# Another order of each engine's work within one pair of heads of a Mamba mixer

## The diff under test

Each engine's list is put in another order within a pass; no operation is added or taken away. On TensorE the transposes of pair i-1 come behind the second projection piece, and the third and fourth spread and the chunk states come into the middle of the third piece. On ScalarE the second eviction follows the first, the relu pieces follow it, the square and the scaled copy of the gated output are parted and put later, `tap` of the second half comes ahead of `state_cast`, and the silu of the first half after the eviction of `z`. On VectorE the second gate multiplication comes behind two of the scalings, and the state recurrence ahead of the multiplication of `M`. One wait of `conv_silu` is on `s_Ye` in the place of `s_g`.

```diff
--- before.py
+++ after.py
@@ -553,26 +553,27 @@
                         outputs(i - 2, 1)
                     if i == 1:
                         table_transposes()
-                    if j < 32:
-                        x_transposes(j, 0)
                     if i < 32:
                         proj(f"x{i}", 1)
                     if j < 32:
-                        x_transposes(j, 1)
+                        x_transposes(j, 0)
                         spread(j, 0)
                         spread(j, 1)
-                    if i < 32:
-                        proj(f"x{i}", 2, lambda: spread(j, 2))
+                        x_transposes(j, 1)
+
+                    def middle():
+                        spread(j, 2)
                         spread(j, 3)
                         states(j)
+
+                    if i < 32:
+                        proj(f"x{i}", 2, middle)
                         proj(f"x{i}", 3, lambda: spread(j, 4))
                         spread(j, 5)
                         proj(f"z{i}", 2)
                         proj(f"z{i}", 3)
                     elif i == 32:
-                        spread(j, 2)
-                        spread(j, 3)
-                        states(j)
+                        middle()
                         spread(j, 4)
                         spread(j, 5)
                 tensor.wait_ge(s_ac, 33)
@@ -643,7 +644,7 @@
                     scalar.wait_ge(s_cv, taps[(k, hf)] + 1)
                     j = int(k[1:]) if k[0] == "x" else 0
                     if j >= 2 and hf == 0:
-                        scalar.wait_ge(s_g, 2 * (j - 1))
+                        scalar.wait_ge(s_Ye, 2 * (j - 1))
                         scalar.wait_ge(s_t1, j - 1)
                     scalar.activation(conv_out(k, hf), acc_half(k, hf), AF.Silu).then_inc(s_sl, 1)
 
@@ -680,10 +681,12 @@
                         scalar.wait_ge(s_Y, 2 * j)
                     scalar.activation(stb[:, :, :], ST[:, :, :], AF.Copy).then_inc(s_stb, 1)
 
-                def gate_out(j):
+                def gate_square(j):
                     scalar.wait_ge(s_g, 2 * j + 2)
                     scalar.wait_ge(s_ac, j + 1)
                     scalar.activation(g2[:, :], gf[:, :], AF.Square).then_inc(s_sq, 1)
+
+                def gate_out(j):
                     if j >= 2:
                         scalar.wait_ge(d_gw[j % 2], 16 * (j // 2))
                     scalar.activation(gw[j % 2][:, :], gf[:, :], AF.Copy,
@@ -738,34 +741,39 @@
                     j = i - 1
                     if i < 32:
                         evict(f"x{i}", 0)
-                    if i >= 2:
-                        gate_out(i - 2)
-                    if i < 32:
                         evict(f"x{i}", 1)
-                        tap(f"x{i}", 0)
                     if j < 32:
                         decay(j, 0)
                         decay(j, 1)
                     if i < 32:
+                        tap(f"x{i}", 0)
+                    if j < 32:
+                        decay(j, 2)
+                    if i >= 2:
+                        gate_square(i - 2)
+                    if j < 32:
+                        decay(j, 3)
+                    if i < 32:
                         evict(f"x{i}", 2)
                     if j < 32:
-                        decay(j, 2)
-                        decay(j, 3)
                         decay_exp(j)
+                        decay(j, 4)
                     if i < 32:
                         evict(f"x{i}", 3)
                     if j < 32:
-                        decay(j, 4)
                         decay(j, 5)
                     if i < 32:
-                        conv_silu(f"x{i}", 0)
+                        tap(f"x{i}", 1)
                     if j < 32:
                         state_cast(j)
                     if i < 32:
-                        tap(f"x{i}", 1)
                         evict(f"z{i}", 2)
+                    if i >= 2:
+                        gate_out(i - 2)
+                    if i < 32:
+                        conv_silu(f"x{i}", 0)
+                        evict(f"z{i}", 3)
                         conv_silu(f"x{i}", 1)
-                        evict(f"z{i}", 3)
                 scalar.wait_ge(s_rv, 1)
                 scalar.activation(rq[:, :], rv[:, :], AF.Sqrt).then_inc(s_rs, 1)
             B.scalar(act)
@@ -845,11 +853,15 @@
                         pYd[:, :], op0=ALU.mult, op1=ALU.add).then_inc(s_Ye, 1)
                     vector.wait_ge(s_v.h, a)
                     vector.wait_ge(s_Ye, 2 * j + hf + 1)
-                    step(vector.tensor_add(t2[hf][:, :], t2[hf][:, :], tE[hf][:, :]))
+                    return s_v.up(vector.tensor_add(t2[hf][:, :], t2[hf][:, :], tE[hf][:, :]))
+
+                def gate(j, hf, m):
+                    vector.wait_ge(s_v.h, m)
                     if hf == 0 and j >= 1:
                         vector.wait_ge(s_gw, j)
                     vector.wait_ge(s_qe, NQ[(f"z{j}", 2 + hf)] + 1)
-                    vector.tensor_mul(gf[:, sl], t2[hf][:, :], sz[j % 2][:, sl]).then_inc(s_g, 1)
+                    vector.tensor_mul(gf[:, 512 * hf:512 * hf + 512], t2[hf][:, :],
+                                      sz[j % 2][:, 512 * hf:512 * hf + 512]).then_inc(s_g, 1)
 
                 vector.memset(raw[0][:, 0:3], 0.0)
                 vector.memset(raw[1][:, 0:3], 0.0)
@@ -909,8 +921,8 @@
                 for i in range(1, 34):
                     j = i - 1
                     if i >= 2:
-                        y_steps(i - 2, 0)
-                        y_steps(i - 2, 1)
+                        gate(i - 2, 0, y_steps(i - 2, 0))
+                        m = y_steps(i - 2, 1)
                     if j < 32:
                         vector.wait_ge(s_t0, j + 1)
                         if j >= 1:
@@ -918,17 +930,20 @@
                         scaled(xddp, pT[0], ddT[:, 0:8, :], j).then_inc(s_e0, 1)
                         vector.wait_ge(s_t1, j + 1)
                         scaled(xdd, pT[1], ddT[:, 8:16, :], j).then_inc(s_e1, 1)
+                    if i >= 2:
+                        gate(i - 2, 1, m)
+                    if j < 32:
                         if j >= 1:
                             vector.wait_ge(s_Y, 2 * j)
                         scaled(xdt, pT[1], dtT, j).then_inc(s_e1, 1)
                     if i < 32:
                         conv(f"x{i}", 0)
                     if j < 32:
+                        state_steps(j)
                         vector.wait_ge(s_E, j + 1)
                         vector.tensor_mul(M[:, :, :], M[:, :, :],
                                           _bc(CBT[:, :, :].rearrange("p c t -> p (c t)"), 1, 2)
                                           ).then_inc(s_M, 1)
-                        state_steps(j)
                     if i < 32:
                         conv(f"x{i}", 1)
                 vector.wait_ge(s_rp, 1)
```

## What the kernel has to compute

```python
zxbcdt = hidden_states @ in_proj_w.T              # 2048 -> 8512
z, xBC, dt = ...                                  # 4096, 4352, 64
xBC = _causal_conv1d(xBC, conv_w, conv_b)         # 4 taps, then silu
x, Bm, Cm = ...                                   # 64 heads of 64; state 128
dt = softplus(dt + dt_bias)
Acs = cumsum(dt * A)                              # within a chunk
Yd = einsum('bcln,bcsn,bhcls,bcshp->bclhp', Cr, Br, exp(segsum(Adt)), xr * dt)
chunk_states = einsum('bcln,bhcl,bclhp->bchpn', Br, decay_states, xr * dt)
prev = scan over chunks: state * exp(Acs_last) + chunk_state
Yo = einsum('bcln,bchpn,bhcl->bclhp', Cr, prev, exp(Acs))
y = Yd + Yo + x * D
y = rmsnorm(y * silu(z)) * norm_w
x = hidden + y @ out_proj_w.T                     # then the experts
```

## Where the time went without the edit

| | before |
|---|---|
| time, median of 3 (lowest to highest) | 2830.8 us (2827.83 to 2847.45) |
| profiled execution, its own time | 2850.52 us |
| its span, slowest core (all cores) | 2847.9 us (2780.2 to 2847.9) |
| PE busy | 2153.7 us (76%) |
| DVE busy | 1067.5 us (37%) |
| ACT busy | 973.7 us (34%) |
| POOL busy | 527.1 us (19%) |
| mean granted TensorE clock, core 0 | 0.902 |

### One profiled run, no edit

The page is one execution under the profiler, slowest core; times in us unless marked ns, Lnnn a source line. Parts: engine busy times, 40 slices in busy tenths (PEclk is TensorE's granted clock), DMA queues, the critical chain, the costliest instruction groups (busy, mean ns, idle before and its releaser), DMA issues.

```text
span 2847.9 us, 35583 instructions; the slowest of 8 cores (2780.2 to 2847.9 us)
## 1 busy us (share of the span) xinstructions
PE 2153.7 (76%) x11962; PEld 1027.1 (36%) x11962; DVE 1067.5 (37%) x1992; ACT 973.7 (34%) x1612; POOL 527.1 (19%) x557
## 2 busy tenths in 40 slices
PE   2778888888888887399957967495737593797795
PEld 1334444344344443144423433142313241343342
DVE  4567667667666666222325211021101020121121
ACT  2556666666675676200110111021101020121121
POOL 0102111211211211100001212131212131232230
PEclk9889999999999999599979988697878797898897
DMA  7799998788788785977758699969999979949857
GB/s 188 150 116 126 129 121 114 109 114 114 107 115 115 106 114 81 179 130 117 210 193 176 153 200 194 203 151 200 189 203 188 193 161 199 193 89 188 187 94 157
DMA packets 113599, 432.07 MB, mean 152 GB/s; under 512 B 32320, under 2 KB 49088, under 8 KB 94080
## 3 DMA queue, kind: packets, MB, share of 16 engines
q0 software_dynamic: 91136, 363.50, 75.3%
q1 hardware_dynamic: 22288, 66.30, 7.3%
HBM read 1016.36 MB, written 156.31 MB: 412 GB/s over the span
## 4 chain that ended last, share of the span: by engine, by line
PE 29%; DMA 20%; another core or an unknown queue 5%; issue 2%; DVE 1%; POOL 0%; SPq 0%; DVEq 0%; ACT 0%; POOLq 0%; ACTq 0%
DMA PD<-wdn,g_wrb 17%; PE pgu L1346 11%; PE pd L1409 9%; PE pm L1051 8%; DMA out<-yb,idxS 2%; DMA xl_scr<-xn 1%; PE ptf L1371 1%; DVE yb L1518 1%; PE ph L1357 0%; DMA ynb<-yn_scr 0%; POOL out L1286 0%; PE pt L1037 0%; DVE xg L1673 0%; DVE yb L1516 0%
## 5 line engine op out<-in xcount | busy, mean ns | idle before, releaser
L429 PE MATMUL pq<-xln,wt 128*128 128x512 bf16 x3184 | 734.9, 383 | 18.7 <-ACT sz L622 16.7
L1346 PE MATMUL pgu<-PG,xTm 128*128 128x512 bf16 x2256 | 543.0, 389 | 59.9 <-DMA PG<-wgb,g_wrb 40.2
L1409 PE MATMUL pd<-PD,hTm 128*128 128x512 bf16 x1320 | 336.5, 411 | 296.7 <-DMA PD<-wdn,g_wrb 296.4
L429 PEld LDWEIGHTS pq<-xln,wt 128*128 128x128 bf16 x3184 | 303.1, 99 | 380.2 <-issue 56.2
L1507 DVE COPY hTm<-ph 128x256 bf16<-128x256 bf16 x165 | 48.2, 292 | 754.8 <-PE ph L1357 754.6
L1346 PEld LDWEIGHTS pgu<-PG,xTm 128*128 128x128 bf16 x2256 | 216.8, 100 | 297.5 <-issue 85.2
L1409 PEld LDWEIGHTS pd<-PD,hTm 128*128 128x128 bf16 x1320 | 132.3, 104 | 451.5 <-issue 338.5
L808 DVE SCALAR_TENSOR_TENSOR acc<-raw,cw,acc 128x1024 f32<-128x1024 bf16 x192 | 246.5, 1284 | 122.2 <-ACT acc L638 108.5
L1490 ACT ACTIVATE yb<-pd,wsel 128x1024 f32<-128x1024 f32 x47 | 52.4, 1114 | 541.5 <-PE pd L1409 541.5
L381 POOL TENSOR_TENSOR accq<-accq,g 128x1024 f32<-128x1024 f32 x32 | 75.1, 2346 | 808.6 <-ACT g L686 808.6
L1286 POOL DMA_INDIRECT out<-yb,g_rt x47 | 75.5, 1606 | 765.0 <-DVE yb L1518 320.2
(11 more groups left out here) (217 smaller groups left out, 2457.2 us busy)
## 6 DMA issues: line engine op xcount, KB each, us to landing
wc<-wga POOLq DMA_DIRECT2D x128, 512.0 KB, 23.1
wt<-w1p POOLq DMA_DIRECT2D x66, 512.0 KB, 19.8
xf<-xin SPq DMA_DIRECT2D x16, 1024.0 KB, 5.5
wc<-wsx POOLq DMA_DIRECT2D x18, 512.0 KB, 50.2
yn_scr<-gw SPq DMA_DIRECT2D x32, 256.0 KB, 2.2
ynb<-yn_scr SPq DMA_DIRECT2D x4, 2048.0 KB, 23.0
g_xln2f<-w2t POOLq DMA_DIRECT2D x8, 1024.0 KB, 27.3
xres<-xin SPq DMA_DIRECT2D x32, 256.0 KB, 5.6
```

The costliest lines, as they stand in the source:

```text
L429: mm = tensor.matmul(pq[q % 2][0:m, 0:b - a], w[:, kc, 0:m], xln[:, kc, a:b], start=(kc == 0), stop=(kc == KC - 1))
L1346: mm = tensor.matmul(pgu[(3 * i + j) % 2][:, :], src[:, kc, :], PG[P][:, j, 512 * kc:512 * kc + 512], start=(kc == 0), stop=(kc == KC - 1))
L1409: mm = tensor.matmul(pd[db // 2][:, (db % 2) * 512:(db % 2) * 512 + 512], hT[i % 2][:, kc, :], PD[P][:, kc, db * 512:db * 512 + 512], star ...
```

## A guess before measuring

The prediction took the order of the engines' lists to bound the mixer loop: 3.3 us a pass over 30 passes gives 99 us, taken as 95 us in all, so 2830.8 - 95 = 2736 us, range 2700 to 2795 us.

## Timing with the edit

New time over old: 0.955, so faster.

The changed kernel takes 2704.4 us (median of 4 runs) against 2832.0 us before, measured beside it: 127.6 us less. The ratio is 0.955 with a 95% interval of 0.9529 to 0.9572; one of the four runs, at 2837.7 us with the cores of one die at a granted clock of 0.82 to 0.83, is left out of it.

What follows compares the result with a forecast made beforehand.

Steps and rivals of the forecast that it cites:

- That order, and no engine's work, bound the loop: Mixer loop: no engine is full, TensorE busy 171 of 200 us; the order of the lists sets the pace.
- The three waits, 4.7 us a pass, can go: TensorE's stops in a mixer pass: 2.6 us for relu pieces, 1.5 us for VectorE, 0.6 us for z's eviction.
- I take 3.3 us a pass, over 30 passes 99 us: Mixer loop: gain counted out of the possible 4.7 us a pass, leaving room for loads and small new waits.
- an early part of the loop is then bound by its loads: Early mixer loop: a 26 us pass needs 128 GB/s, while full DMA engines moved 127 GB/s.
- The stages behind the mixer start earlier by as much: Behind the mixer loop: stages start earlier by the loop's gain and keep their length; 95 us taken in all.
- The rival, a lower clock for denser matmuls: Whole loop: TensorE granted 0.81, a 26 us pass becomes 32 us, about 2880 us; slower by over 1% had chance 0.04.
- the third spread's later place on TensorE: TensorE's list: third spread half a projection piece later, among the moves meant to remove up to 4.7 us a pass.

Runs made afterwards that it cites:

- the relu part: Kernel before with relu pieces right behind the second eviction, square, scaled copy and second gate multiplication later, TensorE's list unchanged: 2759.8 us, ratio 0.9736.

## Afterwards

### Why the prediction was right in its direction and short in its size

**The main cause.** The largest part of the gain comes from the order of ScalarE's list. Before, the relu pieces, which ScalarE makes from TensorE's first two decay spreads and which free a PSUM bank for the third, stood behind the square of the gated output, its scaled copy, an eviction and the first tap. The square itself waited 3.9 us a pass for VectorE's gate multiplication, and TensorE stopped 2.6 us in each of 31 passes. With only ScalarE's and VectorE's lists changed in this part, that wait fell from 80.4 to 1.0 us in all, the last projection of the loop came 68.6 us earlier, and the kernel took 0.9736 of its time (2759.8 us). The second part, tap of the second convolution half ahead of the state's cast and the state recurrence ahead of the multiplication of M, took the wait for VectorE from 47.6 to 7.5 us, brought the last projection 45.8 us earlier alone, and the kernel to 0.9815 (2787.6 us). TensorE's new list adds 96.2 - 68.6 = 27.6 us on top of the relu part. In sum the loop ended 141.3 us earlier, and the whole kernel gained 127.6 us.

**That order, and no engine's work, bound the loop** was right: from 200 to 400 us TensorE's busy time went from 171.5 to 199.9 us with no operation removed.

**The three waits, 4.7 us a pass, can go.** Right: none of the three is left ahead of the last projection. (The 4.7 us also took in waits of up to 5.4 us behind the loop; on one core inside the loop they are 76.8, 40.5 and 16.6 us for 30, 30 and 29 stops, 4.5 us a pass.) A pass got 141.3/31 = 4.6 us shorter, but that this is so near to 4.7 us is partly chance. On one core, from 208 us to the last projection, the time in which TensorE isn't busy fell from 134.0 to 7.2 us, 4.1 us a pass. The other 0.5 us a pass is a term that the prediction did not have: TensorE's busy time for the same work fell from 785.6 to 770.0 us, at a granted clock of 1.00 where it had been 0.99.

**"I take 3.3 us a pass, over 30 passes 99 us"** is the term that was mis-sized. It was held down by the loads: a pass of 26 us needs 128 GB/s, and full DMA engines had moved 127 GB/s, so "an early part of the loop is then bound by its loads". The engines did fill up (share 1.01, 130 GB/s), but the early part ran best, at 199.85 us busy of 200. From 400 to 800 us the weights took 39.1 us to land, more than a pass of 26.56 us, where it had been 14.2 us, and yet TensorE waited 8.7 us for them in all, 6.1 us of it after 700 us: they are asked for far enough ahead. With half of the casts taken out of the changed kernel the loop ended only 8.4 us earlier, so the full queue was worth no more than that.

**"The stages behind the mixer start earlier by as much."** This step failed by 10.2 us. The loads of the output projection's weights are issued when the last projection is done, and in the changed kernel they queue behind casts that are still under way; the last of them to land took 51.6 us from its issue, and 42.3 us before. From the last projection to the first matmul of the next stage it took 70.4 us, and 60.2 us before. With two casts a pass fewer both kernels took about 55 us (55.6 and 54.7 us). The 37.0 us that TensorE waits ahead of the output projection, 19.9 us before, overstates this loss, because the work behind the last projection, which hides part of the load, also got shorter by 8.9 us (29.5 to 20.6 us).

**The rival, a lower clock for denser matmuls,** did not occur. The granted clock was 0.99 to 1.00 from 200 to 1000 us, the level of 2.4 GHz, with TensorE busy for up to 99.9% of the time. It was lower, 0.95 to 0.97, in the loops of two kernels with one part of the change alone (the second part, and TensorE's new list), and in both TensorE was busy for a smaller share than in the changed kernel.

**What the prediction did not see:** the pieces of the change are not independent. It counted the third spread's later place on TensorE among the reasons for the gain. Alone, TensorE's new list makes the kernel 3.4% slower (2930.4 us, the last projection 99.1 us later), since a wait inside a projection piece also delays the eviction that ScalarE's old list wants first: ScalarE waited 4.8 us a pass for such pieces, and 1.5 us before. With ScalarE's new list it is worth 27.6 us.

### What to carry to other kernels

When the busiest engine stops for a result that another engine has all inputs for, look at what stands ahead of that result in the other engine's list, its waits as well as its work, and move the result ahead of them first. Moving the consumer is the second step; done without the first it can lose what the pair of moves gains. "Perfetto Trace Analysis" of the Trainium skill, section "Optimization Strategy", says to find the gaps on the engine that matters, find what releases them, and make those dependencies start sooner or end faster; the trace agrees here, with a gap of 80.4 us that fell to 1.0 us with the lists of ScalarE and VectorE changed and TensorE's left as it was.

Shortening a compute loop raises the rate at which it asks for loads. Whether that costs anything is read at the loop's end as well as in it: here 8.4 us in the loop and 10.2 us in the loads of the next stage.

### What the runs showed of the hardware that was not expected

VectorE's convolution and GpSimd's addition slow each other down when they overlap. In the kernel before the addition ran beside VectorE's scalings, which read PSUM, and took 2.35 us; in the changed kernel ScalarE's square comes later, and the addition falls into the convolution. The addition (L381) and the convolution, each first before and then after, in answers for one line of the kernel before (L808) and of the changed one (L816), with minimum, median and maximum ns (the addition's rows are from 300 to 950 us, the convolution's from 600 to 900 us):

```profile
L381 POOL TENSOR_TENSOR accq<-accq,g x21: 2343/2347/2353, 313.4 to 927.6; 128x1024 f32<-128x1024 f32 x21
...
L808 DVE SCALAR_TENSOR_TENSOR acc<-raw,cw,acc x59: 1283/1284/1286, 607.7 to 899.6; 128x1024 f32<-128x1024 bf16 x59
```

```profile
L381 POOL TENSOR_TENSOR accq<-accq,g x25: 2901/3193/3197, 297.5 to 926.1; 128x1024 f32<-128x1024 f32 x25
...
L816 DVE SCALAR_TENSOR_TENSOR acc<-raw,cw,acc x68: 1275/1283/3193, 605.2 to 899.2; 128x1024 f32<-128x1024 bf16 x68
```

The addition grows from 2.35 to 3.19 us, and one convolution step in each first half from 1.28 to 3.19 us, so that its three steps take 5.96 us and not 4.06 us. VectorE's busy time rose by 52 us over the kernel with the same instructions. "SBUF — State Buffer" of the Trainium skill, section "Who interferes with whom", says that a VectorE instruction with two SBUF inputs contends with a GpSimd instruction that reads SBUF, that the shared port pair is an exclusive lock, and that issue order decides who blocks. The trace agrees: where the addition starts at 899.52 us, 0.3 us into a convolution step of 1.28 us, it is longer by 0.85 us, and the next step is longer by 1.9 us. No loss from it shows here: TensorE did not wait for VectorE at all from 300 us to the last projection. The kernel was not run without the overlap.
